# Last self-attention on one core: the next maxima's turns and a score pair ahead of the first key tile's value products

## The chip, the cores and the metric

The kernel runs on one core of a Trainium2 chip. A core has TensorE (matrix products and turns, that is transposes, written to PSUM), VectorE, ScalarE, GpSimd (called Pool) and SyncE (called SP, it issues the DMAs), each with its own program; they meet only at semaphores. The metric is the device time of one execution in microseconds (us), as a median over runs.

## The reference

Two batches of 512 rows of 128 features pass through four stages: a cross-attention with 16 heads, a mixture of 8 experts, a second cross-attention with 8 heads, and a block with self-attention and again 8 experts, two per row. The change lies in that self-attention:

```
xn = layer_norm(x, g1, b1)                      # 2 x 512 x 128
q, k, v = split(xn @ Wq, xn @ Wk, xn @ Wv)      # 16 heads of 8 features
attn = softmax(q k^T / sqrt(8))                 # 512 x 512 per head
x = x + (attn v) @ Wo
```

## The kernel before

The self-attention is cut into eight units, u = 0 to 7: a batch b and a group g of four heads. For a unit three things are computed, and neighbouring units overlap.

First the maxima. `score_pair()` computes the scores of 128 query rows for two heads in one PSUM tile of 1024 columns (two bf16 matmuls, line 717); VectorE takes their row maxima (line 1468). A unit has eight pairs. Behind the eighth, Pool splits the maxima in two bf16 parts (`mparts`, lines 1628 to 1630), and `maxima(u)` on TensorE turns them (four small turns, line 740). ScalarE copies the result (line 1069), and SP's DMAs lay it as extra rows beside the queries.

Then the exponentials. The unit runs over four key tiles kt of 128 keys and in each over four heads j: one matmul makes the transposed scores with the maxima subtracted (`sst`, line 788), ScalarE takes the exponential (line 1093).

Last the products. `values(u, kt, half)` multiplies eight blocks of these with the values (line 730): eight float32 matmuls of 32 columns of weights each, two halves per key tile, summed over the key tiles in one PSUM tile. `back(u)` turns the finished unit's result (four float32 turns, line 748), and VectorE divides by the sums of the exponentials (lines 1479 and 1480).

The order on TensorE is written out by hand in `self_attention()`. The score pairs run ahead of the units: `PAIRS[u][kt]` says how many pairs are issued behind head j = 1 and how many at the end of the key tile. It is (2, 1) in unit 0, (1, 1) in units 1 to 3, in key tiles 0 and 1 of unit 4 and in unit 5, (1, 0) in key tiles 2 and 3 of unit 4 and in key tiles 0 and 1 of unit 6, and (0, 0) in the rest. `warm()` issues matmuls whose result nobody reads; unit 0 has two in every key tile. In the last two units parts of the experts' stage are mixed in (`ffn1_first`), in key tile 1 of unit 6 the turns of the normalised rows (`xt(4, 0)`, line 328).

PSUM tiles are taken from rings: W (`sst`, the turned maxima and others) has three, S (pairs, `back` and others) has two, A (the products) has one. `claim()` takes the next of a ring and waits until its last reader has freed it. Key tile kt's value products are issued in key tile kt + 1; key tile 0's are the exception that both halves come together, at j = 3 of key tile 1, behind `back(u - 1)`. VectorE's program takes, in key tile 1, the maxima of the pair of j = 1, then `back(u - 1)`, then the maxima of the pair at the end; ScalarE's takes the four exponentials and then the copy of the next unit's turned maxima.

Of the kernel before, what the change touches and what calls it, by code (L numbers as in the profile page):

```python
# [43 lines left out]
def build(nc, t, out):  # L44
    B, S, D = t["x"].shape
    _, T, C = t["ctx_768"].shape
# [19 lines left out]
    with ctx:  # L66
# [82 lines left out]
        def hidden(n, b):  # L149

            if n == 0:
# [108 lines left out]
        PAIRS = [[(2, 1)] * QT] + [[(1, 1)] * QT] * 3 + [[(1, 1), (1, 1), (1, 0), (1, 0)], [(1, 1)] * QT,  # L260
                                                         [(1, 0), (1, 0), (0, 0), (0, 0)], [(0, 0)] * QT]
# [18 lines left out]
        def taken(eng, key):  # L280

            eng.wait_ge(freed(key), at[key][1] + 1)
# [14 lines left out]
        def _(pe):  # L297
# [3 lines left out]
            def claim(ring, key):  # L301

                bank = RING[ring][uses[ring] % len(RING[ring])]
                assert key not in at, key
                at[key] = (bank, turns[bank])
                if turns[bank]:
                    pe.wait_ge(FREE[bank], turns[bank])
                uses[ring] += 1
                turns[bank] += 1
                return BANK[bank]  # L310

            def warm(ring, count):

                bank = RING[ring][uses[ring] % len(RING[ring])]
                if turns[bank]:
                    pe.wait_ge(FREE[bank], turns[bank])
                for _ in range(count):
                    mm(BANK[bank][:, 0:S].rearrange("p (q k) -> p q k", q=QT), identb[:, :],
                       identb[:, :].unsqueeze(1).broadcast_to([P, QT, P]), start=True, stop=True)

            def full(key):
                return FULL[at[key][0]]
# [383 lines left out]
            def score_pair():  # L706
                u, k = next(pairs, (None, None))
                if u is None:
                    return
                b, g = units[u]  # L710
                if k == 0 and (b, g) in ((0, 0), (0, 1), (1, 0), (1, 2)):
                    pe.wait_ge(stacked[2 * b + (g + 1) // 2], 16 * 4)
                q = k // 2
                ps = claim("S", ("ss", u, k))
                for i in range(2):
                    c, r = 2 * g + k % 2, slice(64 * i, 64 * i + TERMS)
                    last = mm(ps[:, 512 * i:512 * i + 512], stackq[b][r, c, q * P:(q + 1) * P],  # L717
                              stackk[b][r, c, :], start=True, stop=True)
                last.then_inc(full(("ss", u, k)), 1)

            def self_attention():
                uu, G = units, HS // G4

                def values(u, kt, half):
                    b, g = uu[u]
                    pv, w = BANK[at[("spv", u)][0]], slice(S // 2 * half, S // 2 * (half + 1))
                    if not half:
                        taken(pe, ("sst", u, kt, G4 - 1))
                    for j in range(G4):
                        last = mm(pv[STRIP * j:STRIP * (j + 1), w], VS[b][:, kt, G4 * g + j, :],  # L730
                                  PT[:, 4 * kt + j, w], start=(kt == 0 and half == 0),
                                  stop=(kt == QT - 1 and half == 1), skip_group_check=True)
                    if half:
                        last.then_inc(full(("spv", u)) if kt == QT - 1 else p_used, 1)

                def maxima(u):
                    pe.wait_ge(mp_ready, u + 1)
                    ps = claim("W", ("smT", u))
                    for q in range(QT):
                        last = tr(ps[0:8, q * 64:(q + 1) * 64].bitcast(BF16),  # L740
                                  mparts[:, u % 2, q, :, :].rearrange("p a h -> p (a h)"), identb[:, :])
                    last.then_inc(full(("smT", u)), 1)

                def back(u):
                    taken(pe, ("spv", u))
                    ps = claim("S", ("sO", u))
                    for q in range(QT):
                        last = tr(ps[:, q * P:(q + 1) * P], OS[:, u % 2, q * P:(q + 1) * P], ident[:, :])
                    last.then_inc(full(("sO", u)), 1)

                def row_outT(b):
                    taken(pe, ("sO", b * G + G - 1))
                    ps = claim("W", ("onT", b))
                    for q in range(QT):
                        last = tr(ps[:, q * P:(q + 1) * P], On[:, q, :, :].rearrange("p h d -> p (h d)"), ident[:, :])
                    last.then_inc(full(("onT", b)), 1)

                def row_project(b):
                    taken(pe, ("onT", b))
                    ps = claim("S", ("sproj", b))  # L760
                    for q in range(QT):
                        last = mm(ps[:, q * D:(q + 1) * D], OT[:, b, q * P:(q + 1) * P], Ws[:, 3, :],
                                  start=True, stop=True)
                    last.then_inc(full(("sproj", b)), 1)

                warm("W", 4)
                for k in range(10):
                    score_pair()
                    warm("W", 3)
                    if k == 8:  # L770
                        maxima(0)
                        xt(3, 1, "W")
                        warm("W", 3)
                queries_keys(1)
                value_rows(1)
                for _ in range(2):
                    score_pair()
                    warm("W", 3)
                for u in range(len(uu)):
                    b, g = uu[u]  # L780
                    if g == 0:
                        taken(pe, ("vs", b))
                    pe.wait_ge(mrow_ready, 16 * 4 * (u + 1))
                    for kt in range(QT):
                        for j in range(G4):
                            c, r = (G4 * g + j) // 2, slice(64 * (j % 2), 64 * (j % 2) + TERMS + 2)
                            ps = claim("W", ("sst", u, kt, j))
                            mm(ps[:, :], stackk[b][r, c, kt * P:(kt + 1) * P], stackq[b][r, c, :],  # L788
                               start=True, stop=True).then_inc(full(("sst", u, kt, j)), 1)
                            if j == 1:  # L790
                                for _ in range(PAIRS[u][kt][0]):
                                    score_pair()
                            if j % 2 and kt == 0 and u:
                                values(u - 1, QT - 1, j // 2)
                            if j == 3 and kt == 1:
                                if u:
                                    back(u - 1)
                                claim("A", ("spv", u))
                                for half in range(2):
                                    values(u, 0, half)  # L800
                            if j % 2 and kt >= 2:
                                values(u, kt - 1, j // 2)
                        if kt == 1 and u + 1 < len(uu):
                            maxima(u + 1)
                        if u and g == 0 and kt == 2:
                            row_outT(b - 1)
                        if u and g == 0 and kt == 3:
                            row_project(b - 1)
                        if u == 0:
                            warm("W", 2)  # L810
                        for _ in range(PAIRS[u][kt][1]):
                            score_pair()
                        ffn1_first(u, kt)
                for half in range(2):
                    values(len(uu) - 1, QT - 1, half)
                back(len(uu) - 1)
                warm("W", 4)
                row_outT(B - 1)
                for e in range(2):
                    downs(0, e)  # L820
                row_project(B - 1)
                for e in range(2, E // 2):
                    downs(0, e)
                warm("C", 12)
# [11 lines left out]
            ffn0()  # L836
            cross1()
            self_attention()
            ffn1_last()

# [920 lines left out]
```

## Time and profile before

| | |
|---|---|
| median of 3 runs | 396.58 us (395.4 to 396.65) |
| the profiled execution | 396.47 us, its span 394.7 us |
| mean granted clock of TensorE | 0.983 |
| TensorE, matmuls | 357.5 us busy, 91% |
| VectorE | 278.4 us busy, 71% |
| ScalarE | 240.4 us busy, 61% |
| Pool | 52.4 us busy, 13% |

The span is the time from the first to the last instruction in the profile; the execution's own time is 1.8 us longer. Busy times are sums over the span; matmuls overlap each other, so a busy TensorE isn't TensorE at its peak. The self-attention's eight units lie between about 261 and 366 us of the span.

### The profile page before, as it was taken

The numbers are of one execution on the slowest core, as the hardware profiler recorded it, in microseconds if no ns is written. First come the engines' busy times: TensorE is split into PE (matmuls) and PEld (weight loads), VectorE is DVE, ScalarE is ACT, GpSimd is POOL, SyncE is SP. The second block draws the span as 40 slices with busy tenths as digits, with TensorE's granted clock in tenths as the row PEclk, the third lists the DMA queues.
The fourth block names the chain that finished last, engine by engine and source line by source line (L and its number), as shares of the span: only waits on it lengthen the run. The fifth ranks groups of instructions, "written<-read, shape, count | busy, mean of one in ns | idle before, by whom it ended". The sixth has DMA issues, their size and how long they took to land.

```text
span 394.7 us, 7668 instructions
## 1 busy us (share of the span) xinstructions
PE 357.5 (91%) x2761; PEld 227.7 (58%) x2761; DVE 278.4 (71%) x849; ACT 240.4 (61%) x697; POOL 52.4 (13%) x91
## 2 busy tenths in 40 slices
PE   6799999999999999897999889886889998898996
PEld 2366886778888666784778676232223343332644
DVE  2376988679888544886678777877899969741363
ACT  2356897767978556233667672144788888777130
POOL 3000480002000010021740202000000001100110
PEclk9999999999999999999599999998999999999999
DMA  7950000000000000000000029014230000000001
GB/s 167 279 129 1 2 2 1 2 2 1 2 2 1 2 0 2 0 2 0 3 0 2 0 84 226 14 41 151 51 83 2 3 1 2 2 1 2 0 27 28
DMA packets 15172, 13.03 MB, mean 33 GB/s; under 512 B 3040, under 2 KB 13503, under 8 KB 15135
## 3 DMA queue, kind: packets, MB, share of 16 engines
q1 hardware_dynamic: 14286, 11.51, 11.6%
q10 hardware_dynamic: 849, 1.04, 1.1%
q8 instruction: 22, 0.36, 0.4%
q14 instruction: 15, 0.12, 0.1%
HBM read 8.80 MB, written 3.67 MB: 32 GB/s over the span
## 4 chain that ended last, share of the span: by engine, by line
PE 62%; DVE 25%; ACT 7%; issue 3%; DMA 2%; POOL 0%; SPq 0%; DVEq 0%; ACTq 0%; POOLq 0%
PE pC L437 8%; PE pC L730 6%; DVE mx L1468 6%; PE pS L405 6%; PE pT L414 5%; ACT R L1093 4%; PE pT L390 3%; PE pS L543 3%; DVE prob L1239 3%; DVE x L1395 3%; PE pS L377 2%; PE pS L717 2%; PE pT L788 2%; PE pC L447 2%; DVE prob L1218 2%
## 5 line engine op out<-in xcount | busy, mean ns | idle before, releaser
L1468 DVE TENSOR_REDUCE mx<-pS 128x2 f32<-128x1024 f32 x64 | 74.4, 1217 | 10.5 <-PE pS L717 10.4
L911 ACT ACTIVATE prob<-prob,nm 128x154 f32<-128x154 f32 x128 | 52.6, 414 | 4.6 <-DVE nm L1218 4.6
L1093 ACT ACTIVATE R<-pT 128x512 f32<-128x512 f32 x84 | 47.6, 605 | 11.0 <-PE pT L788 10.0
L437 PE MATMUL pC<-space,turned 128*128 128x128 f32 x384 | 51.6, 278 | 0.0
L437 PEld LDWEIGHTS pC<-space,turned 128*128 128x128 f32 x384 | 47.6, 195 | 0.5 <-issue 0.5
L405 PE MATMUL pS<-space,R 64*128 64x154 f32 x384 | 39.3, 325 | 5.8 <-ACT prob L915 3.2
L924 ACT COPY turned<-pT 128x512 f32<-128x512 f32 x48 | 28.0, 584 | 26.3 <-PE pT L414 26.2
L1239 DVE TENSOR_TENSOR prob<-prob,rz 128x616 f32<-128x616 f32 x48 | 39.5, 823 | 1.6
L730 PE MATMUL pC<-R,space 128*32 128x256 f32 x512 | 39.9, 397 | 0.0
L405 PEld LDWEIGHTS pS<-space,R 64*128 64x128 f32 x384 | 28.5, 194 | 19.7 <-issue 12.9
L1218 DVE CUSTOM_DVE_ANT_0 prob<-pS,maskb 128x154 f32<-128x154 f32 x128 | 32.9, 313 | 8.5 <-PE pS L405 8.0
L414 PE MATMUL pT<-ident,prob 128*128 128x128 f32 x192 | 32.2, 292 | 4.5 <-DVE prob L1239 2.6
L717 PE MATMUL pS<-space 48*128 48x512 bf16 x128 | 25.1, 384 | 8.0 <-DVE mx L1468 7.9
L1093 ACT ACTIVATE R<-pC 128x512 f32<-128x512 f32 x44 | 26.6, 606 | 4.0 <-PE pC L788 3.5
L414 PEld LDWEIGHTS pT<-ident,prob 128*128 128x128 f32 x192 | 20.8, 144 | 13.5 <-issue 7.9
L788 PE MATMUL pT<-space 50*128 50x512 bf16 x84 | 25.7, 385 | 1.8 <-ACT R L1093 1.8
L915 ACT ACTIVATE prob<-pS,nm 128x154 f32<-128x154 f32 x64 | 24.1, 396 | 0.3 <-DVE nm L1228 0.2
L911 ACT ACTIVATION_READ_ACCUMULATOR prob<-prob,nm 128x1 f32 x128 | 24.2, 189 | 0.0
L717 PEld LDWEIGHTS pS<-space 48*128 48x128 bf16 x128 | 6.3, 93 | 27.9 <-DVE mx L1468 15.4
L1558 POOL TENSOR_SCALAR ve<-mv 128x4 f32<-128x4 f32 x8 | 1.8, 227 | 152.5 <-DVE mv L1145 80.2
L730 PEld LDWEIGHTS pC<-R,space 128*32 128x32 f32 x512 | 11.2, 109 | 16.0 <-issue 13.7
L788 PE MATMUL pC<-space 50*128 50x512 bf16 x44 | 16.8, 383 | 2.3 <-ACT R L1093 2.3
(225 smaller groups left out, 608.4 us busy)
## 6 DMA issues: line engine op xcount, KB each, us to landing
parts_scratch<-space SPq DMA_DIRECT2D x6, 256.0 KB, 2.2
space<-parts_scratch SPq DMA_DIRECT2D x8, 192.0 KB, 3.6
space<-parts_scratch SPq DMA_DIRECT2D x4, 288.0 KB, 5.6
parts_scratch<-space SPq DMA_DIRECT2D x2, 384.0 KB, 2.6
parts_scratch<-space SPq DMA_DIRECT2D x6, 128.0 KB, 2.2
x<-in_x_dram SPq DMA_DIRECT2D x2, 256.0 KB, 6.9
space<-in_L_xattn_Wq_dram ACTq DMA_DIRECT2D x2, 256.0 KB, 8.5
space<-in_L_xattn_Wo_dram SPq DMA_DIRECT2D x1, 512.0 KB, 10.4
```

What stands on the lines that cost most here:

```text
L405: last = mm(ps[:, 512 * i + T * j:512 * i + T * (j + 1)], a.QT[b][r, c, q * P:(q + 1) * P], a.KT[r, c, b, :], start=True, stop=True, skip_ ...
L414: last = tr(ps[:, j * P:(j + 1) * P], prob[:, k % PSLOTS, CHUNK[j]:CHUNK[j] + P], ident[:, :])
L437: last = mm(ps[:, 0:D], turned[:, k % 3, j * P:(j + 1) * P], a.VO[:, b, g, j, :], start=(g == 0 and j == 0), stop=False, skip_group_check= ...
L717: last = mm(ps[:, 512 * i:512 * i + 512], stackq[b][r, c, q * P:(q + 1) * P], stackk[b][r, c, :], start=True, stop=True)
L730: last = mm(pv[STRIP * j:STRIP * (j + 1), w], VS[b][:, kt, G4 * g + j, :], PT[:, 4 * kt + j, w], start=(kt == 0 and half == 0), stop=(kt = ...
L788: mm(ps[:, :], stackk[b][r, c, kt * P:(kt + 1) * P], stackq[b][r, c, :], start=True, stop=True).then_inc(full(("sst", u, kt, j)), 1)
L911: last = A.activation(p, p, ACT.Exp, bias=nm[:, k % 4, j:j + 1], scale=-1.0, accum_out=z[:, k % 4, j:j + 1])
L924: cp(turned[:, k % 3, :], ps[:, :]).then_inc(freed(("pt", n, t)), 1)
L1093: A.activation(PT[:, 4 * kt + j, :], ps[:, :], ACT.Exp, scale=SSCALE)\
L1218: last = V.tensor_tensor_reduce(prob[:, t % PSLOTS, j * TP:j * TP + T], ps[:, c:c + T], maskb[:, q, :], -1.0, LARGEST, ALU.add, ALU.min, n ...
L1239: tt(o, o, rz[:, k % 4, :].unsqueeze(2).broadcast_to([P, G4, T]), ALU.mult).then_inc(p_ready, 1)
L1468: V.tensor_reduce(mx[:, u % 2, k // 2, j:j + 2], ps[:, :].rearrange("p (i k) -> p i k", i=2), AX.X, ALU.max).then_inc(freed(("ss", u, k)), 1)
```

## The change

It concerns what TensorE issues in key tile 1 of a unit, behind the last `sst` and `back(u - 1)`. Before: both halves of key tile 0's value products, then the turns of the next unit's maxima, then (in unit 0) two warming matmuls, then the score pair of the key tile's end. After: the turns of the maxima, the score pair, both halves of the value products, then (in unit 0) the warming matmuls. In unit 6 there is no pair at this place, in unit 7 neither pair nor maxima, so unit 7 is unchanged. The programs of the other engines are unchanged.

```diff
                             if j == 3 and kt == 1:
                                 if u:
                                     back(u - 1)
+                                if u + 1 < len(uu):
+                                    maxima(u + 1)
+                                for _ in range(PAIRS[u][kt][1]):
+                                    score_pair()
                                 claim("A", ("spv", u))
                                 for half in range(2):
                                     values(u, 0, half)
                             if j % 2 and kt >= 2:
                                 values(u, kt - 1, j // 2)
-                        if kt == 1 and u + 1 < len(uu):
-                            maxima(u + 1)
                         if u and g == 0 and kt == 2:
                             row_outT(b - 1)
                         if u and g == 0 and kt == 3:
                             row_project(b - 1)
                         if u == 0:
                             warm("W", 2)
-                        for _ in range(PAIRS[u][kt][1]):
-                            score_pair()
+                        if kt != 1:
+                            for _ in range(PAIRS[u][kt][1]):
+                                score_pair()
                         ffn1_first(u, kt)
```

## Rows read from the trace of the kernel before

**Rows 1.** The page, the chain that ended last, shares by engine.

```profile
PE 62%; DVE 25%; ACT 7%; issue 3%; DMA 2%; POOL 0%; SPq 0%; DVEq 0%; ACTq 0%; POOLq 0%
```

**Rows 2.** Timeline of TensorE, units 3 and 4: start, duration, engine, line, tiles.

```profile
311.07 0.39 PE L717 MATMUL pS<-space 48*128 48x512 bf16 x2
...
317.78 0.66 PE L748 MATMUL pS<-ident,prob 128*128 128x128 f32 x4
318.37 1.07 PE L730 MATMUL pC<-R,space 128*32 128x256 f32 x16
319.26 0.39 PE L740 MATMUL pT<-identb,mparts 128*8 128x128 bf16 x4
319.58 0.39 PE L717 MATMUL pS<-space 48*128 48x512 bf16 x2
319.80 0.38 PE L788 MATMUL pC<-space 50*128 50x512 bf16 x1
...
320.02 0.38 PE L717 MATMUL pS<-space 48*128 48x512 bf16 x2
320.33 0.64 PE L730 MATMUL pC<-R,space 128*32 128x256 f32 x8
320.90 0.09 PEld L788 LDWEIGHTS pT<-space 50*128 50x128 bf16 x1 [0.41 <-issue]
...
321.82 0.65 PE L755 MATMUL pT<-ident,prob 128*128 128x128 f32 x4
322.40 0.39 PE L788 MATMUL pT<-space 50*128 50x512 bf16 x1
```

**Rows 3.** Timeline of VectorE, units 3 and 4; in brackets the idle time before.

```profile
309.26 9.34 DVE L1468 TENSOR_REDUCE mx<-pS 128x2 f32<-128x1024 f32 x8 [0.92 <-PE pS L717]
...
320.01 2.35 DVE L1468 TENSOR_REDUCE mx<-pS 128x2 f32<-128x1024 f32 x2 [0.92 <-PE pS L717]
```

**Rows 4.** Timeline of units 5 (330) and 6 (342), TensorE and Pool.

```profile
330.13 0.63 PE L748 MATMUL pS<-ident,prob 128*128 128x128 f32 x4 [0.46 <-DVE mx L1468]
...
330.61 0.20 POOL L1630 CAST mparts<-mr 128x16 bf16<-128x16 f32 x1
...
342.36 1.07 PE L730 MATMUL pC<-R,space 128*32 128x256 f32 x16
...
343.01 0.20 POOL L1630 CAST mparts<-mr 128x16 bf16<-128x16 f32 x1
...
343.26 0.39 PE L740 MATMUL pT<-identb,mparts 128*8 128x128 bf16 x4
```

**Rows 5.** Timeline of unit 0, TensorE, Pool and VectorE.

```profile
268.51 0.39 PE L717 MATMUL pS<-space 48*128 48x512 bf16 x2 [2.15 <-DVE mx L1468]
...
269.12 1.93 PE L730 MATMUL pC<-R,space 128*32 128x256 f32 x16
...
270.21 0.20 POOL L1630 CAST mparts<-mr 128x16 bf16<-128x16 f32 x1
...
270.83 0.63 PE L740 MATMUL pC<-identb,mparts 128*8 128x128 bf16 x4
...
271.39 1.03 PE L318 MATMUL pT<-identb 128*128 128x512 bf16 x2
...
272.36 0.39 PE L717 MATMUL pS<-space 48*128 48x512 bf16 x2
272.59 0.38 PE L788 MATMUL pT<-space 50*128 50x512 bf16 x2
...
272.79 3.49 DVE L1468 TENSOR_REDUCE mx<-pS 128x2 f32<-128x1024 f32 x3 [2.08 <-PE pS L717]
...
274.07 0.39 PE L717 MATMUL pS<-space 48*128 48x512 bf16 x2 [0.89 <-DVE mx L1468]
```

**Rows 6.** Windows: from:to, length, five engines' busy time, granted clock, DMA.

```profile
270.00:271.00 1.00, 1.00 (x14) 0.43 (x7) 0.71 (x1) 0.31 (x1) 0.34 (x2) 0.50 0.45 149
272.00:272.50 0.50, 0.50 (x3) 0.12 (x4) 0.00 (x0) 0.07 (x1) 0.00 (x0) 0.67 0.00 0
```

## The prediction

> **What bounds the kernel now.** I read the page first: TensorE holds 62% of the chain that ended last, VectorE 25% [rows 1]. Shares over the whole span don't say what a turn of two blocks is worth, so I then went to the last attention's timeline, unit by unit. A regular unit lasts 10.75 us: this score pair's maximum starts at 309.26 in unit 3 and at 320.01 in unit 4 [rows 3]. Within one, VectorE takes the maxima of eight score pairs in one unbroken run of 9.34 us (1.16 us from one start to the next), does `back`'s two operations, and then sits idle for 0.92 us until the next pair arrives [rows 3]. It looks like the bound, with one bubble, and the bubble lies behind the value products that the change moves. The rows of TensorE show why I don't believe in it: TensorE runs through almost without a wait too. Call the pairs of a unit from this place d (end of key tile 1), e, f (both of key tile 2), g, h, ... In unit 3, f's matmuls start at 311.07, and its tile is full 0.43 us later (as d: 319.58 to 320.01), at 311.50; VectorE reaches it at 309.26 + 2 x 1.16 = 311.58 [rows 2, 3]. So f has a slack of 0.08 us. Whatever delays TensorE between `back` and f by more than 0.08 us delays VectorE, and nothing that makes d early helps unless f comes earlier too.
>
> **The change part by part.** No instruction and no DMA is added or removed, and the rings are claimed in the same order, so every tile keeps its PSUM bank. On TensorE, behind sst(u,1,3) and `back`, the order values, maxima turns, pair becomes maxima turns, pair, values. ScalarE and VectorE keep their programs.
>
> *Units 1 to 5, TensorE.* From start to start, before: `back` to values 0.59, values to maxima turns 0.89, to pair 0.32, to the first sst of key tile 2 0.22, sum 2.02 (317.78 to 319.80) [rows 2]. After: `back` to maxima turns 0.58 (four float32 turns followed by a bf16 matmul: 321.82 to 322.40), maxima turns to pair 0.32, pair to values 0.31 (320.02 to 320.33). Values to sst is not in the trace for 16 matmuls; for 8 it is 0.57 (320.33 to 320.90), and 16 last 0.43 longer than 8 (1.07 against 0.64), so 1.00; at least 0.89, as in front of the maxima turns [rows 2]. Sum 2.21, so sst(u,2,0) is late by 0.19 (0.08 at the low end). The pair and the sst matmuls now stand apart: the seam that cost 0.22 is replaced by two, in front of and behind the values. The weight load of an sst behind values sat idle 0.41 us on nothing but issue [rows 2]. The Trainium skill (TensorEngine Tiling (Array Packing), Key Properties) says that changing the tiling mode drains TensorE; the pair and the sst use one mode, the values another, so the new order puts one more change between them. Its direction agrees with that sum; the page gives no price.
>
> *Units 1 to 5, VectorE.* d is full at `back` + 0.58 + 0.32 + 0.43 = 1.33, in unit 4's terms 319.11, where VectorE's `back` ends at 319.09: the bubble of 0.92 closes. But e follows sst(u,2,0), so it is full at 319.80 + 0.19 + 0.22 + 0.43 = 320.64, 0.37 after d's maximum is done, and f is later than before by 0.19. VectorE's start of f moves by 0.19 - 0.08 = +0.11. The bubble reappears in front of e and f. From f on the run is unbroken as before, so units 1, 2 and 3 (the same pattern; in units 1 and 5 a `carried` of four operations stands in the run too) give +0.11 each, 0 at the low end, 0.33 together. In unit 4 key tile 2 has no f and TensorE alone is the chain: the whole +0.19. In unit 5 the turns must wait for Pool: `mparts` is ready at 330.81, plus 0.05 for the wait, where `back` + 0.58 is 330.71 [rows 4]: 0.15 more, so +0.26. Units 1 to 5: 0.33 + 0.19 + 0.26 = +0.78. ScalarE copies the turned maxima sooner, and starts key tile 2's exponentials 0.19 later, behind the sst that they read; VectorE's `back` is where it was. SP's fills of the maxima rows start about 0.7 us earlier; nobody waits for them now, so no gain.
>
> *Unit 6.* Its last pair's maximum stands behind a normalisation, Pool's `mparts` is ready only at 343.21, and the turns start at 343.26, exactly when the values end (342.36 + 0.89) [rows 4]. The values were the cover of that wait. After: TensorE stands from 342.36 to 343.26, then turns, values at +0.32, and xT's turns at +1.00 behind these: 344.58 where they were at 343.26 + 0.32 = 343.58. Here no pair follows (its count is 0), so nothing is bought with it: +1.00 (0.89 with the short values). Late next is ScalarE's xT, then sst(6,2,1), then the gate; TensorE carries the chain from there, so I pass it on whole.
>
> *Unit 0.* Its turns wait as well: `mparts` is ready at 270.41, the values (269.12 to 270.83) cover it [rows 5]. After: turns at 270.5, pair at 271.1, values 271.6. This stretch runs at 1.2 GHz (granted clock 0.50), after TensorE had stood 2.15 us in front of the pair at 268.51, and comes back to 2.4 GHz about 272.4 [rows 5, 6]. If it does so again, 0.8 us of the values pass at the slow pace (0.8 of 1.71), the other half takes 0.5, the two warming matmuls 0.55 at full clock (1.0 slow: 271.39 to 272.36): sst(0,2,0) at about 273.4 for 272.59. But this unit has three pairs a key tile, and f waited for d's maximum to 274.07; d is now 1.2 us earlier, so f follows e at once: 273.4 + 0.22 + 0.22, about 273.9. The unit goes on from f: -0.1 to -0.2. I take -0.1; bounds -0.75 (full clock at once: values 0.9 and warming 0.55 end 0.6 sooner) and +1.5 (below).
>
> Sum: 0.78 + 1.00 - 0.10 = +1.7. On the profiled execution's 396.47 (span 394.7 and 1.8 around it) that is 398.2; the median of the runs is 0.1 above that execution, so 398.3. What a measurement here can tell from no change is 0.3%, 1.2 us.
>
> **The rivals.**
> A, *the bubble is the bound* (faster): if early maxima let VectorE run on, units 1, 2, 3 and 5 each give back most of the bubble, min(0.92, 0.89 - 0.22 for what TensorE needs) = 0.7, and unit 4 nothing: -2.8 + 1.0 in unit 6 - 0.1 = -1.9, 394.7. For it: VectorE's unbroken runs. Against it: f's 0.08. It decides itself at f. Before, f's matmuls start 2.24 us behind d's (309.26 - 0.43 = 308.83 to 311.07); after, 1.00 + 0.31 - 0.22 more, 3.3. VectorE needs f within 2 x 1.16 = 2.32 to run on, so A holds only as far as TensorE does better than the sum of its rows. 10%.
> B, *it evens out*: the seams cost the low end (0 in units 1 to 3, 0.08 in unit 4, 0.15 in unit 5, 0.89 in unit 6) and unit 0 gives 0.75: +0.4, 397.0. It asks for the short values everywhere and for full clock in unit 0. 25%.
> C, *the clock stays low*: in unit 0 TensorE now stands 1.4 us more (269.1 to 270.5) inside the 1.2 GHz stretch. If the clock comes back only after key tile 2, values and warming take 1.71 + 1.0 and f starts at about 275.2 (+1.1), with some slow matmuls behind it: +1.5 in place of -0.1, 399.9. For it: the clock fell after one stand. Against: of the 3.3 us in which it is low, two would still be unbroken work. The Trainium skill (TensorE: Matmul & The Clock Gate, What's actually happening) says that the throttled state is the default and activity releases it; that rule speaks for C, while the trace shows only that the clock returned during unbroken work. 12%.
> D, forecast: 53%, its own range 397.6 to 399.0.
>
> Range: A is left out below, the worst of C above: 396.6 to 400.0. Faster by over 0.3%: A and a tail of B, 0.10. Within: the rest of B and the low end of D, 0.27. Slower: 0.63.
>
> **What would show it.** VectorE's idle time in front of d falls from 0.92 to about 0, and 0.3 to 0.6 us appear in front of e and of f. `back` to the first sst of key tile 2 grows from 2.02 to about 2.2. In unit 6 TensorE idles 0.9 us in front of L740, released by Pool's `mparts`, and L328 moves 1 us against `back`. The distance from one d to the next grows by 0.1 in the regular units. In unit 0 the clock's return and f's start tell C from D. I am wrong if the values behind the pair cost less than 0.9 us of TensorE, if f isn't late, or if unit 6's stall is caught up before the tail.

## The result and the profile after

The changed kernel takes 401.05 us (median of 20 executions, 397.3 to 405.19), the kernel before 396.11 beside it: ratio 1.0109, 95% interval 1.0076 to 1.0142, so 4.3 us slower (3.0 to 5.6), where +1.7 was forecast in a range that ended at 400.0. The medians are of all executions, the ratio leaves out those that lie over 1.5% above the fastest of their kernel, and so says less than the medians' 4.9. The direction was right, the size was not.

The profiled execution took 399.28 us (span 397.5), only 2.8 more than the one of before. Single executions of one kernel differ by up to 8 us, the kernel before too (393.6 to 400.2), and much of that arises ahead of the changed place: the first turns of the maxima (L740) start between 252.9 and 259.4 us in the 18 profiles of this study. I therefore measure from these turns to the end of the span and call it the last part: 394.7 - 254.96 = 139.7 us before, 397.5 - 254.22 = 143.3 after, +3.5 (spans are read to 0.1 us, so a last part is good to 0.1).

The chain by engine, on the page of the changed kernel; TensorE's share is up from 62% [rows 1]:

```profile
PE 64%; DVE 23%; ACT 6%; issue 3%; DMA 2%; POOL 1%; SPq 0%; ACTq 0%; DVEq 0%; POOLq 0%
```

The timeline of TensorE from `back` (L748) in unit 3, which answers to [rows 2]:

```profile
308.15 0.66 PE L748 MATMUL pS<-ident,prob 128*128 128x128 f32 x4
308.74 0.39 PE L740 MATMUL pC<-identb,mparts 128*8 128x128 bf16 x4
309.06 0.39 PE L717 MATMUL pS<-space 48*128 48x512 bf16 x2
309.38 1.07 PE L730 MATMUL pC<-R,space 128*32 128x256 f32 x16
310.38 0.39 PE L788 MATMUL pT<-space 50*128 50x512 bf16 x2
...
319.10 0.65 PE L748 MATMUL pS<-ident,prob 128*128 128x128 f32 x4
```

From `back` to the first sst of key tile 2 it is 310.38 - 308.15 = 2.23 us for 2.02, made of 0.59, 0.32, 0.32 and 1.00, each seam within 0.01 of what was added up. The unit lasts 319.10 - 308.15 = 10.95 us for 10.74. VectorE in the same stretch, for [rows 3]:

```profile
309.17 0.29 DVE L1483 TENSOR_TENSOR prob<-pS,zs 128x128 f32<-128x128 f32 x1
309.49 1.23 DVE L1471 TENSOR_REDUCE mx<-pS 128x2 f32<-128x1024 f32 x1
311.03 1.23 DVE L1471 TENSOR_REDUCE mx<-pS 128x2 f32<-128x1024 f32 x1 [0.32 <-PE pS L717]
312.84 7.07 DVE L1471 TENSOR_REDUCE mx<-pS 128x2 f32<-128x1024 f32 x6 [0.58 <-PE pS L717]
```

The bubble (VectorE's idle time) of 0.92 us in front of d is gone, and stands again as 0.32 in front of e and 0.58 in front of f. Nothing was saved. Unit 6, for [rows 4], and then unit 0, for [rows 5], TensorE and VectorE:

```profile
343.68 0.66 PE L748 MATMUL pS<-ident,prob 128*128 128x128 f32 x4
345.17 0.33 PE L740 MATMUL pT<-identb,mparts 128*8 128x128 bf16 x3 [0.83 <-POOL mparts L1633]
345.39 1.03 PE L730 MATMUL pC<-R,space 128*32 128x256 f32 x13
346.35 0.66 PE L328 MATMUL pT<-ident,xh 128*128 128x128 f32 x4
```

```profile
267.77 0.39 PE L717 MATMUL pS<-space 48*128 48x512 bf16 x2 [2.15 <-DVE mx L1471]
269.73 0.59 PE L740 MATMUL pC<-identb,mparts 128*8 128x128 bf16 x4 [1.35 <-POOL mparts L1633]
270.79 1.94 PE L730 MATMUL pC<-R,space 128*32 128x256 f32 x16
272.66 1.03 PE L318 MATMUL pT<-identb 128*128 128x512 bf16 x2
...
274.70 2.36 DVE L1471 TENSOR_REDUCE mx<-pS 128x2 f32<-128x1024 f32 x2 [2.58 <-PE pS L717]
```

And the windows of that stretch (from:to, length, five busy times, the granted clock, then DMA), for [rows 6]:

```profile
268.00:269.00 1.00, 0.38 (x4) 0.00 (x0) 1.00 (x2) 0.58 (x2) 0.09 (x1) 0.72 1.03 338
271.00:272.00 1.00, 1.00 (x12) 0.39 (x8) 1.00 (x1) 0.00 (x0) 0.00 (x0) 0.50 0.06 16
273.00:274.00 1.00, 1.00 (x4) 0.13 (x4) 0.00 (x0) 0.00 (x0) 0.00 (x0) 0.50 0.01 4
275.00:276.00 1.00, 1.00 (x12) 0.30 (x11) 1.00 (x2) 0.35 (x1) 0.00 (x0) 0.87 1.08 213
```

In unit 6 TensorE stands 0.83 us for Pool, and xT's turns come 346.35 - 343.68 = 2.67 us behind `back`, 1.8 before. In unit 0 TensorE stands 2.15 us, works 0.6, stands 1.35 more, and by the windows' means the clock is at 1.2 GHz from 268.4 to 275.3; before it was low from 268.9 to 272.3. That is rival C.

The distances from one `back` to the next add up; the first column runs from the pair behind the standstill of unit 0 (268.51 before, 267.77 after) to unit 1's `back`:

| | unit 0 | 1 | 2 | 3 | 4 | 5 | 6 | 7 |
|---|---|---|---|---|---|---|---|---|
| before | 16.11 | 11.77 | 10.65 | 10.74 | 12.35 | 11.65 | 16.09 | 8.83 |
| after | 17.56 | 11.98 | 10.84 | 10.95 | 12.55 | 12.03 | 16.96 | 8.83 |
| more | 1.45 | 0.21 | 0.19 | 0.21 | 0.20 | 0.38 | 0.87 | 0 |

Units 1 to 6 give 2.06 us, unit 0 gives 1.45, together the 3.5 of the last part.

### The profile page after: what moved, and what is told of

Its sections match the earlier page's. It is cut to its first block, busy times and chain, and to the rows that moved or that the text cites. A ratio compares the mean times of both kernels' runs of the same rounds, so it can differ in the third digit from the quotient of the medians.

```text
span 397.5 us, 7668 instructions
## 1 busy us (share of the span) xinstructions
PE 357.5 (90%) x2761; PEld 226.3 (57%) x2761; DVE 279.3 (70%) x849; ACT 240.0 (60%) x697; POOL 52.5 (13%) x91
## 4 chain that ended last, share of the span: by engine, by line
PE 64%; DVE 23%; ACT 6%; issue 3%; DMA 2%; POOL 1%; SPq 0%; ACTq 0%; DVEq 0%; POOLq 0%
PE pC L437 8%; PE pC L730 7%; DVE mx L1471 6%; PE pS L405 6%; PE pT L414 5%; PE pT L390 3%; PE pS L543 3%; PE pS L377 3%; ACT R L1096 3%; DVE prob L1242 3%; PE pS L717 3%; PE pT L788 2%; PE pC L447 2%; DVE prob L1221 2%; DMA masku<-in_mask_1x1xSxS_bk_dram 2%
## 5 line engine op out<-in xcount | busy, mean ns | idle before, releaser
L1471 DVE TENSOR_REDUCE mx<-pS 128x2 f32<-128x1024 f32 x64 | 75.2, 1218 | 12.3 <-PE pS L717 12.0
L1096 ACT ACTIVATE R<-pT 128x512 f32<-128x512 f32 x84 | 47.6, 604 | 15.7 <-PE pT L788 15.1
L437 PE MATMUL pC<-space,turned 128*128 128x128 f32 x384 | 50.7, 275 | 0.0
L437 PEld LDWEIGHTS pC<-space,turned 128*128 128x128 f32 x384 | 46.7, 192 | 0.5 <-issue 0.5
L788 PE MATMUL pC<-space 50*128 50x512 bf16 x44 | 16.9, 384 | 2.4 <-ACT R L1096 2.3
```

The lines of the kernel that those rows point to most:

```text
L437: last = mm(ps[:, 0:D], turned[:, k % 3, j * P:(j + 1) * P], a.VO[:, b, g, j, :], start=(g == 0 and j == 0), stop=False, skip_group_check= ...
L1096: A.activation(PT[:, 4 * kt + j, :], ps[:, :], ACT.Exp, scale=SSCALE)\
L1471: V.tensor_reduce(mx[:, u % 2, k // 2, j:j + 2], ps[:, :].rearrange("p (i k) -> p i k", i=2), AX.X, ALU.max).then_inc(freed(("ss", u, k)), 1)
```

## The experiments

The theory that I took to the chip (K): 2.06 us are TensorE's seams and unit 6's stall, all the rest is TensorE's clock, which falls for standing still. K2, in the later expectations, says more of the clock: a standstill inside a 1.2 GHz stretch makes the stretch last twice as long. Rival S (below, under e1) puts all of it on the seams and the stall. The tables give the ratio with its interval and, since single executions scatter so widely, the mean over all executions less that of the kernel before beside it, in us with its standard error. The change itself has +4.7 ± 0.7 by that measure.

**Parts of the change alone.** In these five the condition of the new order is narrowed, and the old order kept elsewhere (the second and third condition of the change, not shown, are narrowed to match):

```diff
-if u + 1 < len(uu):
+if 1 <= u <= 6:      # e1; e2: u == 0; e3: 1 <= u <= 5; e10: u == 6; e12: 1 <= u <= 4
     maxima(u + 1)
     for _ in range(PAIRS[u][kt][1]):
         score_pair()
```

> New order in units 1 to 6, old order in unit 0. Theory K (the result is two things: 2.1 us from TensorE's seams and unit 6's stall, and the rest, about 2, from TensorE's clock in unit 0): +2.0 us against the kernel before, some 2 less than the whole change, and in its trace the last attention's 1.2 GHz stretch is one of 3.4 us as before, not 6.8. Rival S (the seams and the stall cost more than the profiled pair shows, in every unit): +3.5 to +4.3 us, the clock's stretch in unit 0 is no matter.

> New order in unit 0 alone. Theory K: +1.5 to +2.3 us against the kernel before, with a 1.2 GHz stretch of 6.8 us in unit 0 in the profile, and unit 1's turns of the result (L748) 1.4 us later against unit 0's first pair of key tile 1. Rival S: within 0.5 us of before, since unit 0 waits for VectorE anyway.

> New order in units 1 to 5, old order in 0 and 6. Theory K: +1.2 us (0.2 a unit, 0.4 in unit 5), back to the first sst of key tile 2 in 2.24 us for 2.02. Rival A of the prediction (VectorE's bubble is the bound): -2.8 us. Rival S: +2 or more.

> New order in unit 6 alone (the turns wait for Pool with nothing in front of them). Theory K2: the profile shows 16.96 us from unit 6's turns of the result to unit 7's, for 16.09 before; in time +0.9 us, and up to +1.8 where a 1.2 GHz stretch follows the standstill in some of the executions. Rival (a stall that the tail takes back): 0.0 to +0.3 us.

> New order in units 1 to 4 alone. Theory K2: 0.2 us a unit in the profile (11.98, 10.84, 10.95, 12.55 us), +0.8 us in time, the mean clock as before (0.982). Rival (the early order in the regular units also buys 1.2 GHz stretches): +1.5 us or more with a mean clock of 0.979 or less.

| new order in | ratio (interval) | mean difference | last part, profile |
|---|---|---|---|
| units 1 to 6 (e1) | 1.0083 (1.0048 to 1.0118) | +3.7 ± 0.8 | 142.6 |
| unit 0 (e2) | 1.0037 (0.9995 to 1.0079) | +2.2 ± 0.9 | 141.0 |
| units 1 to 5 (e3) | 1.0073 (1.0035 to 1.0111) | +2.6 ± 0.8 | 143.0 |
| unit 6 (e10) | 1.0030 (0.9990 to 1.0071) | +0.8 ± 0.7 | 140.6 |
| units 1 to 4 (e12) | 1.0075 (1.0035 to 1.0115) | +1.6 ± 0.7 | 140.5 |

The last part of before is 139.7. Units 1 to 4 and unit 6 fit: 140.5 and 140.6 are +0.8 and +0.8, and their distances are those of the table to 0.02. e12's time does not settle it: its ratio is +3.0 us (1.4 to 4.6), above K and in the range of its rival, its mean difference +1.6 ± 0.7 agrees with both, and the mean granted clock of its executions, 0.980, is that of the kernel before beside it (0.981), as K2 asks. e2 fits, 141.0. But e1 and e3 are above K (2.06 and 1.19): by 0.9 and 2.1 us in the last part, by 1.6 and 1.4 in the mean difference. By their times alone that is rival S's forecast for both. Their profiles speak against S and say where the time went: the distances of units 1 to 4 are those of the table to 0.02 in both. In e3, 0.6 us of it is unit 0, in the old order, whose clock fell earlier than in the profile of before (more below), and then the clock fell in unit 5, and the 16 value matmuls took 1.93 us for 1.07; its timeline of TensorE, then two windows:

```profile
332.11 0.63 PE L748 MATMUL pS<-ident,prob 128*128 128x128 f32 x4 [0.46 <-DVE mx L1473]
332.84 0.56 PE L740 MATMUL pT<-identb,mparts 128*8 128x128 bf16 x4
333.33 0.61 PE L717 MATMUL pS<-space 48*128 48x512 bf16 x2
333.87 1.93 PE L730 MATMUL pC<-R,space 128*32 128x256 f32 x16
```

```profile
332.00:333.00 1.00, 0.79 (x7) 0.58 (x8) 1.00 (x1) 0.68 (x2) 0.61 (x3) 0.96 0.00 0
334.00:335.00 1.00, 1.00 (x12) 0.46 (x14) 1.00 (x1) 0.01 (x1) 0.00 (x0) 0.50 0.06 16
```

Unit 5 took 13.52 us for 12.03 there, and in e1 the same happened in unit 6 behind its stall, 17.94 for 16.96. So K lacked a term; it comes back below.

**The pair alone moved (e4)**, in units 1 to 5, the turns left behind the values:

```diff
+if 1 <= u <= 5:
+    for _ in range(PAIRS[u][kt][1]):
+        score_pair()
 claim("A", ("spv", u))
```

> Units 1 to 5: the score pair ahead of the value products, the turns of the maxima left behind them; the rest as before. TensorE's seams by the rows: back to pair 0.58, pair to values 0.31, values to turns 0.89, turns to sst 0.32, sum 2.10 for 2.02. Theory K (f is what counts, with its slack of 0.08): VectorE's idle time in front of d gone, and yet +0.0 to +0.3 us in all. Rival A: -2.8 us, since d is even earlier than in the change. If what costs is not TensorE's time but the turns or the early pair itself, +1 us or more.

Measured 1.0062 (1.0024 to 1.0100), mean +2.6 ± 0.7, last part 142.8. Rival A is out, and K's number too: a unit grew by 0.46 us (unit 2: 11.11), twice as much as in the change. TensorE's timeline shows the wait that I had not reckoned:

```profile
307.18 0.66 PE L748 MATMUL pS<-ident,prob 128*128 128x128 f32 x4
308.06 0.39 PE L717 MATMUL pS<-space 48*128 48x512 bf16 x2 [0.22 <-DVE mx L1472]
308.38 1.07 PE L730 MATMUL pC<-R,space 128*32 128x256 f32 x16
```

The pair needs the PSUM tile that was claimed two places back, whose maximum ends as VectorE starts `back` at 307.92. Straight behind `back`, the pair stands in front of a tile that isn't free, with the values queued behind it; 0.88 us instead of 0.58. In the change the turns fill just that time.

**VectorE's bubbles once more (e7)**: e3 with the second half of the values behind pair e.

```diff
-for half in range(2):
+for half in range(1 if 1 <= u <= 5 else 2):
     values(u, 0, half)
+if j == 1 and kt == 2 and 1 <= u <= 5:
+    values(u, 0, 1)
```

> As the new order in units 1 to 5 alone, but only the first half of key tile 0's value products stands behind the early pair; the second half follows the pair e of the next key tile. e is then full about 0.5 us earlier, f where it was. Theory K (f's place in TensorE's order paces the unit): the idle time in front of e goes from 0.32 to 0, that in front of f grows, and the distances from one unit's turns to the next stay at 11.98, 10.84, 10.95, 12.55 us within 0.1. Rival A (VectorE's bubbles are what costs): each distance falls by 0.3 us.

One execution: 398.97 us; distances 11.96, 10.82, 10.92, 12.54 us, last part 141.4. VectorE around `back`:

```profile
309.84 0.29 DVE L1487 TENSOR_TENSOR prob<-pS,zs 128x128 f32<-128x128 f32 x1
310.16 2.36 DVE L1475 TENSOR_REDUCE mx<-pS 128x2 f32<-128x1024 f32 x2
313.48 7.08 DVE L1475 TENSOR_REDUCE mx<-pS 128x2 f32<-128x1024 f32 x6 [0.96 <-PE pS L717]
```

d and e now run back to back, the whole bubble stands in front of f (0.96), and the unit is as long as before this edit. So VectorE's bubbles are worth nothing as long as f's place in TensorE's order stays. With e4, where f came 0.48 us later behind `back` than before and the unit grew by 0.46, it shows that f paces the unit.

**The clock.** Five kernels fill TensorE's standstills with warming matmuls, whose results nobody reads. e5 is e2 with `warm("W", 3)` ahead of the turns in unit 0; e8 is the whole change with the same in units 0 and 6; e6, e11 and e13 put them where TensorE stands for VectorE in unit 0, e6 and e11 in the kernel before, e13 in the changed one; e14 is e11 once more:

```diff
-for _ in range(PAIRS[u][kt][0]):
+for n in range(PAIRS[u][kt][0]):
+    if n and kt == 1:          # e6: if n:
+        warm("W", 10)          # e6: 4
     score_pair()
```

> New order in unit 0 alone, with three warming matmuls ahead of the maxima's turns, where TensorE stood 1.35 us. Theory K2 (the standstill inside the 1.2 GHz stretch makes it last twice as long): the profile shows one stretch of 3.4 us there and the unit no longer than before; -0.5 to +0.5 us against the kernel before, where unit 0 alone without them measured 1.0037. Rival (the order itself costs in unit 0, whatever the clock does): +1.5 us as without them.

> The whole change, with three warming matmuls ahead of the turns in unit 0 and in unit 6, where TensorE waited for Pool. Theory K2 (the change costs 2.1 us of TensorE's time in units 1 to 6, and the rest is 1.2 GHz stretches bought by its standing still): +2.1 to +2.8 us against before, 1.5 to 2 less than the change itself; the mean clock of its runs near 0.980 where the change had 0.975. Rival (the clock stretches are chance and hit both alike): +4 us as the change.

> Old order everywhere, with four warming matmuls between the two pairs behind head 1 in unit 0's four key tiles, where TensorE stood 0.9 to 2.15 us for VectorE. Theory K2 (the clock falls for that standing): no 1.2 GHz stretch between 260 and 290 us of the profile, and -1.0 to -1.5 us against before. Rival (unit 0 is paced by VectorE and the two PSUM tiles of its ring, the clock is hidden): within 0.4 us of before.

> Old order everywhere, with ten warming matmuls (2.1 us at full clock) between the two pairs behind head 1 in unit 0's key tile 1 alone, in place of the standstill of 2.15 us; four of them, after which TensorE still stood 1.73 us, had kept the clock from falling in no way. Theory K2 (the standstill is what the clock falls for): no 1.2 GHz stretch around 265 to 276 us in the profile, -1 us against the kernel before and a mean clock of 0.99. Rival (the clock falls for more than this standstill): the stretch stays, and the ten at half pace cost up to 2 us: +1 to +2 us.

> The whole change, with the ten warming matmuls between the two pairs in unit 0's key tile 1. Theory K2: no 1.2 GHz stretch in unit 0 although TensorE still waits for Pool there; the unit is then no longer than in the old order with the same filling (15.03 us from the pair behind the filling to unit 1's turns of the result), within 0.4; units 1 to 6 cost their 2.06 us; together +1.0 to +1.8 us against the kernel before and 2.5 to 3.5 us more than the filled old order beside it. Rival (the early order in unit 0 costs by itself): unit 0 1 us longer or more.

> The old order with the filled standstill once more: -1.1 us against the kernel before (its first profile had 138.6 us from the first turns of the maxima to the end, before 139.7), if the first result, 0.9963 with an interval to 1.0001, was no chance. Rival: within 0.3 us.

| kernel | ratio (interval) | mean difference | last part |
|---|---|---|---|
| unit 0 new, filled (e5) | 1.0020 (0.9983 to 1.0057) | +1.3 ± 0.9 | 140.5 |
| change, filled in 0 and 6 (e8) | 1.0070 (1.0031 to 1.0108) | +2.4 ± 0.9 | 142.7 |
| before, four in unit 0's key tiles (e6) | 1.0050 (1.0005 to 1.0095) | +1.1 ± 0.7 | 142.2 |
| before, ten in key tile 1 (e11) | 0.9963 (0.9925 to 1.0001) | -1.3 ± 0.7 | 138.6 |
| the same again (e14) | 0.9940 (0.9903 to 0.9978) | -1.1 ± 0.9 | 138.7 |
| change, ten in key tile 1 (e13) | 1.0005 (0.9971 to 1.0040) | +1.9 ± 1.0 | 141.7 |

The miss is e6: after its four TensorE still stood 1.73 us, the clock fell all the same, and the later fours then passed at half pace; unit 0 took 17.99 us. e5 and e8 didn't test what they were to: in both profiles the clock had fallen before the pair already. In time e8 came out in its range (+2.1 to +2.8), e5 above it (-0.5 to +0.5). So no run shows by itself that filling the 1.35 us in front of the turns shortens the stretch. Filling the whole standstill in front of the pair kept the clock up, in all three profiles (e11, e13, e14). TensorE and the windows in e14:

```profile
266.53 0.39 PE L717 MATMUL pS<-space 48*128 48x512 bf16 x2 [0.40 <-DVE mx L1470]
266.85 2.33 PE L318 MATMUL pT<-identb 128*128 128x512 bf16 x10
269.11 0.39 PE L717 MATMUL pS<-space 48*128 48x512 bf16 x2
```

```profile
266.00:270.00 4.00, 3.60 (x26) 1.38 (x28) 3.88 (x5) 2.25 (x5) 0.00 (x0) 1.00 0.63 209
270.00:274.00 4.00, 2.81 (x34) 0.86 (x30) 2.96 (x4) 2.50 (x5) 0.62 (x3) 1.00 0.27 91
274.00:278.00 4.00, 3.11 (x32) 0.80 (x36) 3.46 (x4) 2.17 (x4) 0.00 (x0) 1.00 0.73 171
```

With the clock up, unit 0 takes 15.02 us in the old order (e14) and 15.06 in the new (e13), although there TensorE stands 1.30 us for Pool, as the timeline of e13 has it:

```profile
270.07 0.39 PE L717 MATMUL pS<-space 48*128 48x512 bf16 x2
270.30 0.38 PE L788 MATMUL pT<-space 50*128 50x512 bf16 x2
271.98 0.39 PE L740 MATMUL pC<-identb,mparts 128*8 128x128 bf16 x4 [1.30 <-POOL mparts L1635]
```

So in unit 0 the new order costs nothing by itself; what it costs is the clock's. In time e13 is 2.9 us above e14 by the means, as expected (2.5 to 3.5); against the kernel before, +1.0 to +1.8 was expected, and its mean says +1.9, its ratio +0.2 (-1.1 to +1.6). In its profile the clock fell in unit 6 (17.95 us for 16.96), which is 1.0 of its last part.

**One more profile of each kernel**, and the change timed again (e9).

> The changed kernel once more, beside the other three on this chip, as their measure: +4.3 us (1.0076 to 1.0142 was its interval); in the profile the units' distances as in the first profile (11.98, 10.84, 10.95, 12.55, 12.03 us) wherever the granted clock is 1.00.

> One more profile of the changed kernel. Theory K2: from the first turns of the maxima to the end 143 to 144.3 us (143.3 and 144.0 before), a 1.2 GHz stretch of 6.8 us in unit 0. Where a stretch falls into units 5 or 6, that unit is 1.0 to 1.5 us longer than 12.03 or 16.96.

> One more profile of the kernel before. Theory K2: from the first turns of the maxima to the end 139.5 to 140.4 us, the stretch in unit 0 3.4 us if it begins behind the pair that ends the standstill, 6.8 if ahead of it, none in units 5 and 6.

e9: 1.0132 (1.0059 to 1.0205), mean +4.4 ± 1.1, last part 144.0. e15: 400.38 us, 144.0. e16, the kernel before: 395.93 us, 140.2. In both e9 and e15 unit 0 took 16.8 us and unit 5 13.5, with the clock low; all other distances are the table's to 0.02. Their sums close: 0.71 + 2.06 + 1.50 = 4.27 over before's 139.74 gives 144.01 for e9.

All profiles together, by unit 0's length and by where its clock fell against the pair behind the standstill:

| unit 0 | old order | new order |
|---|---|---|
| fell behind the pair | 15.9 to 16.1 (4 profiles); four warming (e6) 18.0 | 17.4, 17.6 |
| fell ahead of it | 16.7 (4 profiles) | 16.8, 16.8; filled 16.9, 17.0 |
| didn't fall (ten warming) | 15.0, 15.0 | 15.1 |

When the clock falls behind the pair, the old order had it back after 3.4 us four times out of four, the new one after 6.8 in both: 1.4 us. When it falls ahead, it is low for 6.8 us in either, and the new order costs 0.1 to 0.2 (e16 has 16.7 in the old order, e9 and e15 16.8 in the new). In e16 the pair behind the standstill starts at 267.42. Its windows, then e6's wait, inside its stretch, and e6's windows:

```profile
265.00:267.00 2.00, 0.27 (x2) 0.00 (x0) 2.00 (x3) 1.35 (x3) 0.00 (x0) 0.79 0.59 195
271.00:273.00 2.00, 2.00 (x8) 0.29 (x6) 0.73 (x1) 0.65 (x2) 0.00 (x0) 0.50 0.00 1
273.00:275.00 2.00, 1.53 (x18) 0.51 (x20) 2.00 (x3) 0.91 (x3) 0.00 (x0) 1.00 0.20 54
```

```profile
269.05 0.59 PE L740 MATMUL pC<-identb,mparts 128*8 128x128 bf16 x4 [0.34 <-POOL mparts L1632]
```

```profile
268.00:270.00 2.00, 1.66 (x22) 0.57 (x12) 1.30 (x2) 1.15 (x3) 0.62 (x3) 0.69 0.56 185
274.00:276.00 2.00, 2.00 (x19) 0.47 (x18) 1.23 (x1) 0.15 (x1) 0.00 (x0) 0.61 0.99 236
```

e6 is the one profile of the old order whose clock fell behind the pair (by 1.65 us) and yet stayed low for 6.8. It fits what the others have in common: in all eleven stretches of 6.8 us of unit 0 TensorE stood inside the stretch, 0.34 us in e6 and more in the rest; in the nine of 3.4 us of units 0, 5 and 6 it stood for 0.13 us at most.

In units 5 and 6 the clock fell in 5 of the 8 profiles whose unit 5 has the new order (the change's three, e1, e3, e7, e8, e13; 1.0 us in unit 6, 1.5 in unit 5), and in none of the nine whose unit 5 has the old one. e4, with the pair alone moved, had none either. The mean granted clock over all executions points the same way: 0.975 for the change (and for e9), 0.981 to 0.983 for the kernel before, 0.986 to 0.988 with the standstill filled (e11, e13, e14).

## Why the prediction was wrong

*Right: TensorE paces the regular units, through f.* The seams came out as added up (2.23 for 2.21), the bubble closed at d and came back at e and f, and e7 shows that it is worth nothing. A unit cost 0.19 to 0.21, not 0.11: 0.14 of it is 0.22 of seam less f's slack of 0.08, the rest arises in VectorE's run from f on. Unit 4 was 0.20 for 0.19, unit 5 0.38 for 0.26.

*Right: unit 6's stall*, 0.87 us for 1.00, passed on whole.

*Units 1 to 6 together* 2.06 us for 1.78: 0.3 of the 2.6 us that were missing.

*Wrong: the term of unit 0*, -0.1. The step "if it does so again" took the clock's return at 272.4 as given, though the new order takes TensorE's work out of just this stretch. It is rival C, and it had 12%. It measured +1.45 us in the profile for C's +1.5, and 0.7 in e9 and e15. But that is against the profile of before, whose clock fell behind the pair; e16's fell ahead of it, as in e9 and e15, and against e16 those two are only 0.1 longer. What the new order costs there depends on where the clock falls. Over the unfilled profiles unit 0 has a mean of 16.4 us in the old order (eight) and 17.2 in the new (four): +0.8. The reason that I gave against C, that two of the 3.3 us would still be unbroken work, was no evidence.

*Wrong: no term for the clock after unit 0.* The forecast looked for low clock where the trace of before showed it. The new order also runs units 5 and 6 with it low in 5 of 8 profiles; 0.8 us on average (5 of 8 times 1.0 to 1.5).

The sum with these means: 2.06 + 0.8 + 0.8 = 3.7, against the 4.3 measured (3.0 to 5.6) and 3.8 between the mean last parts of the three profiles of the change and the two of before. *Open:* by what mechanism unit 5's clock falls. Its stretch begins 0.8 and 0.7 us behind `back` in e3 and e9 (by the windows), where the new order has stood or done small work instead of the values for barely a microsecond; the standstills before that are in the old order as well. That it goes with the new order is a count of 5 of 8 against 0 of 9, not an experiment on the cause.

*Rival A* is excluded by e3, e7 and e4: where it asked for time saved, e3 and e4 took 2.6 us more, and e7 left the units as long. *Rival B* asked for the short seams and for full clock in unit 0, and neither came.

## What to carry to other kernels

A bubble on the busiest-looking engine is worth what the next item behind it allows: find the first instruction that both engines reach at the same time (here f, slack 0.08 us), and see whether the edit brings it forward. Work that is moved away from in front of a wait was its cover; list each wait that it covered, in every iteration and not in the regular one alone, and where the waiting engine is TensorE, price the clock there as well. To judge an edit of a microsecond among executions that scatter by eight, cut the profile at an instruction ahead of the edit and compare the parts behind it.

## What the runs showed of the hardware

The clock fell around a standstill of 2.15 us, between matmuls on either side, in all fourteen profiles that have it, and still around one of 1.73 (e6); with the same place filled by ten matmuls it stayed at 2.4 GHz in three profiles out of three. It then stayed low for 3.4 us where TensorE worked on, and for 6.8 where it stood once more inside the stretch. The filling costs nothing there and makes the kernel before 0.4 to 0.6% faster (0.9963, whose interval just reaches 1, and 0.9940), the fastest version of this study. At 1.2 GHz the 16 value matmuls took 1.93 us for 1.07. In unit 0, where TensorE waits for VectorE's maxima, a low stretch of 3.4 us cost the old order 0.9 to 1.1 us and one of 6.8 us 1.7 (15.9 to 16.1 and 16.7 for 15.0). The Trainium skill (TensorE: Matmul & The Clock Gate, HAM oscillation — how this bites in real kernels) describes a kernel whose TensorE waits for a DMA, 3 to 5 us in every round, and starts each round at the low clock; here a shorter wait, 2.15 us for VectorE, was followed by work at 1.2 GHz too, and with the wait filled (e11, e13, e14) by work at 2.4.
